# Attention's products of the values: two places of two key tiles in a step instead of four places of one

## The chip, the cores and the metric

The kernel runs on one core of a Trainium2 chip. The metric is the time of one execution on the device in microseconds (us), the median of several runs.

## The reference

One layer of gated cross-attention and a mixture of experts, in float32, on 8 sequences of 512 tokens with 1024 features. Only the attention is touched by the change. With 32 heads of 32 features in 8 groups (4 heads share the keys and values of a group):

```
scores = einsum('bgrqd,bgkd->bgrqk', q, k) / sqrt(32)
scores = where(causal_mask, -inf, scores); scores = where(padding_mask, -inf, scores)
w      = softmax(scores, axis=-1)
out    = einsum('bgrqk,bgkd->bgrqd', w, v)
x      = x + tanh(g) * (out @ Wo.T + bo)
```

Before it stand a layer norm and the projections of queries, keys and values, and behind it a router and experts (34 segments of weights over tiles of 128 tokens), which take the second two thirds of the time.

## The kernel before

The program is a sequence of stages, each a block in which every engine runs its own instruction stream and meets the others by semaphores. `attention` (from L549 on) has 64 steps, one for each sequence and group. A step has four heads, r = 0 to 3. Queries are split into four tiles of 128, n = 0 to 3, keys into four tiles of 128, kt = 0 to 3. The loops over steps are unrolled by four (`in_fours`): one pass of the hardware loop is four steps.

What each engine does for a head:

- TensorE (PE), `scores` L751: one product of 97 rows of queries and keys for each query tile, into one of three PSUM buffers s1 (`BANK`). The product may start when VectorE has read what the buffer held before: three products earlier as a rule (`REUSE`); the last tile of the step's fourth head takes buffer 1, which waits for the product only two before it.
- VectorE (DVE), `masked` L708: adds the mask, scales, takes the minimum of the row, and writes the tile to SBUF (sm, a ring of four heads).
- ScalarE (ACT), `exponentials` L651: exp, with the sum of the row.
- VectorE, `invert` L714: 1/sum for the head's four tiles. GpSimd (POOL), `normalise` L629: multiplies by it.
- TensorE, `transposes` L762: four transposes for each key tile, into tp[0] (kt 0, 1) and tp[1] (kt 2, 3). The first of a head waits for GpSimd and for ScalarE's copy of tp[0] of the head before, that of kt 2 for VectorE's copy of tp[1].
- ScalarE `left_keys` L659 copies tp[0], VectorE `right_keys` L720 copies tp[1], both into pt, which holds the transposed weights of four heads, in two buffers for even and odd steps.
- TensorE, `values` L773: for one key tile kt, one product for each of the four heads, 32 columns of the array each (`tile_position`), which accumulate in the PSUM buffer pv. In float32 each is two weight loads and two matmuls, so a key tile is 8 of each. ScalarE `values_out` L665 copies pv when all four key tiles are in, at the first head of the next step after two of its exponentials, and `store` L670 sends it out.

The engines work at different heads at the same time. In block r of step i, TensorE makes the scores of the head three ahead, interleaved with the transposes of head r (a score, then a key tile's four transposes, four times), and then the values of the step before. VectorE in block r inverts the head one ahead, copies tp[1] of head r - 1, and then masks the head three ahead. ScalarE in block r does the exponentials of the head two ahead and then copies tp[0] of head r. GpSimd normalises the head one ahead. SyncE loads the next queries and keys, and the next values when the values of an earlier step are consumed (`load_values`, which waits for a multiple of four key tiles). In steps 0 to 3, ScalarE and GpSimd also split the weights of the output projection.

Of the kernel before, what the change touches and what calls it, by code (L numbers as in the profile page):

```python
# [75 lines left out]
def after(eng, sem, count):  # L76

    if not (isinstance(count, int) and count <= 0):
        eng.wait_ge(sem, count)
# [14 lines left out]
def in_fours(eng, n, body):  # L94


    for slot in range(4):
        body(slot, 0, slot)
    with eng.Fori(1, n // 4 - 1) as j:
        for slot in range(4):  # L100
            body(j * 4 + slot, j, slot)
    for slot in range(4):
        body(n - 4 + slot, n // 4 - 1, slot)


def within(i, n):

    return not isinstance(i, int) or 0 <= i < n
# [227 lines left out]
class AttentionLoads:  # L336


    D3, ROWS, RING = 3 * HD, 3 * HD + 1, 4
# [209 lines left out]
def attention(nc, first, o_cols, wo_t, w):  # L549

    with ExitStack() as ctx:
        t = Tools(nc, ctx, "a")
        ticks = t.sem("ticks")
        STEPS = BATCH * GROUPS
        RING = first.RING
# [30 lines left out]
        def item(i, r, ahead):  # L586

            return (i, r + ahead) if r + ahead < HPG else (i + 1, r + ahead - HPG)

        with nc.Block() as block:  # L590
            @block.sync
            def _(sp):
                def load(i, quarter, slot):

                    after(sp, s1_ready, (i - 1) * NQ)
                    carry(sp, ticks)
                    first.queries_and_keys(sp, i, (quarter + slot // RING) // 2, slot % 2)

                def load_values(i, slot):
                    after(sp, pv_ready, (i - (RING - 1)) * ST)  # L600
                    carry(sp, ticks)
                    first.values(sp, i, slot % RING)

                def load_weights(c):
                    sp.dma_start(w_raw[:, c % 2, :], wo_t[c * P:(c + 1) * P, :]).then_inc(w_in[c % 2], 16)

                for c in range(2):
                    load_weights(c)

                def step(i, quarter, slot):  # L610
                    if within(i + 2, STEPS):
                        load(i + 2, quarter, slot + 2)
                        load_values(i + 2, slot + 2)
                    for r in range(HPG):
                        c = chunk(i, r)
                        if c is not None and c + 2 < KC:
                            sp.wait_ge(w_lo, c + 1)
                            load_weights(c + 2)
                in_fours(sp, STEPS, step)
# [125 lines left out]
            @block.tensor  # L745
            def _(pe):
                def scores(i, r, slot, n):

                    q = r * ST + n
                    after(pe, s1_least, i * NQ + (q + 1 - REUSE[q]))  # L750
                    nc.tensor.matmul(s1[BANK[q]][:, :], qs[slot % 2][:, r, n * P:(n + 1) * P], ks[slot % 2][:, :],  # L751
                                     start=True, stop=True).then_inc(s1_ready, 1)

                def transposes(i, r, kt):

                    if kt == 0:
                        pe.wait_ge(p_norm, i * NQ + (r * ST + ST))
                        after(pe, pt_left, i * HPG + r)
                    elif kt == 2:
                        after(pe, pt_right, i * HPG + r)  # L760
                    for n in range(ST):
                        done = nc.tensor.transpose(tp[kt // 2][:, kt % 2, n * P:(n + 1) * P],  # L762
                                                   sm[r][:, n, kt * P:(kt + 1) * P], ident[:, :])
                    if kt % 2 == 1:
                        done.then_inc(tp_ready, 1)

                def values(i, quarter, slot, kt):
                    pe.wait_ge(pt_left if kt < 2 else pt_right, i * HPG + HPG)
                    if kt == 0:
                        pe.wait_ge(v_in[slot % RING], quarter * 16 + 16)  # L770
                        after(pe, pv_out, i)
                    for r in range(HPG):
                        done = nc.tensor.matmul(pv[r * HD:(r + 1) * HD, :], vs[slot % RING][:, kt, :],  # L773
                                                pt[slot % 2][:, kt, r, :], start=kt == 0, stop=kt == ST - 1,
                                                tile_position=(0, r * HD))
                    done.then_inc(pv_ready, 1)

                pe.wait_ge(s_id, 2)
                pe.wait_ge(qk_in[0], 112)
                for r in range(3):  # L780
                    for n in range(ST):
                        scores(0, r, 0, n)

                def step(i, quarter, slot):
                    for r in range(HPG):
                        k, head = item(i, r, 3)
                        if r == 1 and within(i + 1, STEPS):
                            pe.wait_ge(qk_in[(slot + 1) % 2], (quarter * 2 + (slot + 1) // 2) * 112 + 112)
                        for n in range(ST):
                            if within(k, STEPS):  # L790
                                scores(k, head, slot if r == 0 else slot + 1, n)
                            transposes(i, r, n)
                        if within(i - 1, STEPS):
                            values(i - 1, quarter + (slot - 1) // RING, slot - 1, r)
                    if not within(i + 1, STEPS):
                        for kt in range(ST):
                            values(i, quarter, slot, kt)
                in_fours(pe, STEPS, step)


# [287 lines left out]
class Opening:  # L1088
# [3 lines left out]
    PARTS, RING = KC + FC, 4  # L1092
# [605 lines left out]
```

## Time and profile before

| | |
|---|---|
| median of 3 runs | 5895.67 us (5888.12 to 5895.7) |
| the profiled execution | 5889.11 us, its span 5887.6 us |
| TensorE matmul busy | 5733.9 us, 97% of the span |
| TensorE weight load, VectorE, ScalarE, GpSimd busy | 78%, 51%, 37%, 26% |
| attention's first product and last product of values | 606.85 us and 1637.3 us |
| attention's passes of four steps in its steady part | 12 from 750.07 to 1510.81 us, 63.4 us each |

Busy shares are a mean over stages. In attention, TensorE, VectorE and ScalarE are each busy over 97% of the time; behind it, in the experts, TensorE alone is. A matmul's end in the profile is a model, and so the weight loads (PEld), which come one for each matmul, are the better marks of where TensorE's stream stands.

### The profile page before, as it was taken

What the parts mean: (1) busy time and instruction counts of PE and PEld (TensorE: products, weight loads), DVE (VectorE), ACT (ScalarE), POOL (GpSimd) and SP (SyncE); (2) the same over time, 40 slices, a digit from 0 to 9 for tenths busy, and PEclk for the clock granted to TensorE, in tenths of its full rate; (3) what the DMA queues carried; (4) which work ended last, traced back from release to release, by engine and by line L of the source; (5) the groups of instructions that cost most, each with busy time, mean ns of one, the idle gap of its engine ahead of it and who ended that gap; (6) DMA issues with size and microseconds to landing.
All of it is one profiled execution on the core that took longest, in us unless ns stands there. A gap on an engine that the chain in (4) does not pass through costs nothing.

```text
span 5887.6 us, 95266 instructions
## 1 busy us (share of the span) xinstructions
PE 5733.9 (97%) x29977; PEld 4619.5 (78%) x29978; DVE 2984.5 (51%) x5176; ACT 2182.0 (37%) x4142; POOL 1504.6 (26%) x1944
## 2 busy tenths in 40 slices
PE   8999899999999959999999999999999999999998
PEld 7879666666678848888888888888888888888887
DVE  5433899999967762223333333333333333335545
ACT  2222899999922221112333333323233222321110
POOL 0012766666634432221000000000000000002322
PEclk9999999999999979999999999999999999999999
DMA  4345333333344434523444444434344334335655
GB/s 153 133 156 155 96 84 87 81 82 87 76 142 150 156 119 164 182 93 119 147 146 142 146 146 143 143 120 154 118 148 142 114 135 142 132 116 198 212 208 192
DMA packets 319724, 803.68 MB, mean 137 GB/s; under 512 B 68688, under 2 KB 112376, under 8 KB 318816
## 3 DMA queue, kind: packets, MB, share of 16 engines
q1 hardware_dynamic: 196032, 385.56, 21.1%
q0 software_dynamic: 65808, 223.14, 11.4%
q10 hardware_dynamic: 57744, 193.49, 8.6%
q8 instruction: 42, 0.69, 0.0%
q14 instruction: 98, 0.80, 0.0%
HBM read 595.83 MB, written 231.39 MB: 141 GB/s over the span
## 4 chain that ended last, share of the span: by engine, by line
PE 63%; DVE 0%; DMA 0%; ACT 0%; issue 0%; POOL 0%; ACTq 0%; DVEq 0%; POOLq 0%
PE e_gu L115 13%; PE e_gu L113 13%; PE e_gu L114 13%; PE e_y_ps L115 6%; PE e_y_ps L114 6%; PE e_y_ps L113 6%; PE e_xt_ps L1582 3%; PE e_at_ps L1620 2%; DVE e_y_out L1544 0%; DMA e_base<-base_rows 0%; DVE e_y_out L1535 0%; DVE e_xt_lo L128 0%; DVE e_act L1554 0%; ACT e_act L1482 0%; ACT e_xt_hi L1451 0%
## 5 line engine op out<-in xcount | busy, mean ns | idle before, releaser
L1554 DVE TENSOR_TENSOR e_act<-e_act,e_gu 128x512 f32<-128x512 f32 x209 | 143.5, 687 | 1385.1 <-ACT e_act L1482 1385.1
L629 POOL TENSOR_SCALAR a_sm<-a_sm,a_rsum 128x512 f32<-128x512 f32 x1024 | 690.9, 694 | 305.5 <-DVE a_rsum L714 305.4
L651 ACT ACTIVATE a_sm<-a_sm,a_least 128x512 f32<-128x512 f32 x1024 | 737.4, 744 | 21.6 <-issue 20.1
L1482 ACT ACTIVATE e_act<-e_gu 128x512 f32<-128x512 f32 x209 | 124.7, 597 | 1646.2 <-PE e_gu L115 1646.2
L708 DVE CUSTOM_DVE_ANT_0 a_sm<-a_s,first_ms 128x512 f32<-128x512 f32 x1024 | 686.3, 691 | 21.5 <-PE a_s L751 15.7
L113 PE MATMUL e_y_ps<-e_w_hi,e_at_hi 128*128 128x512 f32 x1672 | 669.8, 401 | 7.3 <-DVE e_at_lo L128 7.3
L113 PE MATMUL e_gu<-e_w_hi,e_xt_hi 128*128 128x512 f32 x1712 | 675.8, 395 | 0.0
L115 PE MATMUL e_gu<-e_w_lo,e_xt_hi 128*128 128x512 f32 x1712 | 667.7, 390 | 0.0
L114 PE MATMUL e_gu<-e_w_hi,e_xt_lo 128*128 128x512 f32 x1712 | 667.0, 390 | 0.0
L115 PE MATMUL e_y_ps<-e_w_lo,e_at_hi 128*128 128x512 f32 x1672 | 653.9, 391 | 0.0
L114 PE MATMUL e_y_ps<-e_w_hi,e_at_lo 128*128 128x512 f32 x1672 | 652.7, 390 | 0.0
L113 PE MATMUL e_gu<-opening_w_hi,e_xt_hi 128*128 128x512 f32 x1632 | 645.5, 396 | 1.9 <-DVE e_xt_lo L128 1.9
L115 PE MATMUL e_gu<-opening_w_lo,e_xt_hi 128*128 128x512 f32 x1632 | 637.5, 391 | 0.0
L114 PE MATMUL e_gu<-opening_w_hi,e_xt_lo 128*128 128x512 f32 x1632 | 636.8, 390 | 0.0
L762 PE MATMUL a_tp<-a_ident,a_sm 128*128 128x128 f32 x4096 | 617.8, 273 | 13.4 <-POOL a_sm L629 7.7
L1404 POOL COPY e_index<-e_tokens 128x1 int32 x145 | 36.4, 251 | 2249.8 <-PE e_xt_ps L1582 2249.8
L762 PEld LDWEIGHTS a_tp<-a_ident,a_sm 128*128 128x128 f32 x4096 | 509.8, 140 | 96.1 <-POOL a_sm L629 11.6
L751 PE MATMUL a_s<-first_ks,first_qs 97*128 97x512 f32 x1024 | 501.6, 492 | 7.0 <-POOL a_ident L122 6.2
L115 PEld LDWEIGHTS e_gu<-e_w_lo,e_xt_hi 128*128 128x128 f32 x1712 | 321.3, 188 | 67.7
L114 PEld LDWEIGHTS e_gu<-e_w_hi,e_xt_lo 128*128 128x128 f32 x1712 | 321.8, 188 | 64.0
L751 PEld LDWEIGHTS a_s<-first_ks,first_qs 97*128 97x128 f32 x1024 | 194.8, 190 | 225.4 <-DVE a_least L708 210.4
L113 PEld LDWEIGHTS e_gu<-e_w_hi,e_xt_hi 128*128 128x128 f32 x1712 | 321.6, 188 | 63.6
(214 smaller groups left out, 10309.8 us busy)
## 6 DMA issues: line engine op xcount, KB each, us to landing
opening_raw<-in_w SPq DMA_DIRECT2D x408, 512.0 KB, 4.9
y_rows<-e_y_out ACTq DMA_DIRECT2D x145, 512.0 KB, 2.6
first_qs<-q_parts SPq DMA_DIRECT2D x192, 256.0 KB
q_parts<-first_qs POOLq DMA_DIRECT2D x64, 512.0 KB, 2.9
opening_x<-h_rows POOLq DMA_DIRECT2D x64, 512.0 KB, 5.1
e_base<-base_rows ACTq DMA_DIRECT2D x64, 512.0 KB, 6.4
y_rows<-h_rows SPq DMA_DIRECT2D x48, 512.0 KB, 4.6
q_x_in<-in_x SPq DMA_DIRECT2D x32, 512.0 KB, 3.5
```

The costliest lines, as they stand in the source:

```text
L113: nc.tensor.matmul(out, a[0], b[0], start=first, stop=False)
L114: nc.tensor.matmul(out, a[1], b[0], start=False, stop=False)
L115: return nc.tensor.matmul(out, a[0], b[1], start=False, stop=last)
L629: nc.gpsimd.tensor_scalar(sm[r][:, n, :], sm[r][:, n, :], rsum[:, r, n:n + 1], 1.0, ALU.mult, ALU.mult).then_inc(p_norm, 1)
L651: nc.scalar.activation(sm[r][:, n, :], sm[r][:, n, :], ACT.Exp, bias=least[:, r, n:n + 1], scale=-1.0, accum_out=total[:, r, n:n + 1]).the ...
L708: nc.vector.tensor_tensor_reduce(out=sm[r][:, n, :], in0=s1[BANK[r * ST + n]][:, :], in1=ms[:, n, :], scale=-SCALE, scalar=3.0e38, op0=ALU ...
L751: nc.tensor.matmul(s1[BANK[q]][:, :], qs[slot % 2][:, r, n * P:(n + 1) * P], ks[slot % 2][:, :], start=True, stop=True).then_inc(s1_ready, 1)
L762: done = nc.tensor.transpose(tp[kt // 2][:, kt % 2, n * P:(n + 1) * P], sm[r][:, n, kt * P:(kt + 1) * P], ident[:, :])
L1482: nc.scalar.activation(act_sb[:, :], gu[:, 0, :], ACT.Silu).then_inc(silu_ready, 1)
L1554: nc.vector.tensor_tensor(act_sb[:, :], act_sb[:, :], gu[:, 1, :], ALU.mult).then_inc(act_ready, 1)
L1582: done = nc.tensor.transpose(xt_ps[:, c, :], x[:, c * P:(c + 1) * P], ident[:, :])
L1620: done = nc.tensor.transpose(at_ps[:, c, :], act_sb[:, c * P:(c + 1) * P], ident[:, :])
```

## The change

On TensorE, the values of the step before are taken at the blocks r = 1 (key tiles 0 and 1) and r = 3 (key tiles 2 and 3). At r = 0 and r = 2 the next block's scores follow the transposes at once. Nothing else is changed: the same instructions in another order on this one engine, the same waits before them, and the other engines' streams are as they were.

```diff
                             transposes(i, r, n)
-                        if within(i - 1, STEPS):
-                            values(i - 1, quarter + (slot - 1) // RING, slot - 1, r)
+                        if r % 2 == 1 and within(i - 1, STEPS):
+                            for kt in range(r - 1, r + 1):
+                                values(i - 1, quarter + (slot - 1) // RING, slot - 1, kt)
```

## Rows read from the trace of the kernel before

**Rows 1.** The page's first part: busy time and share of each engine.

```profile
PE 5733.9 (97%) x29977; PEld 4619.5 (78%) x29978; DVE 2984.5 (51%) x5176; ACT 2182.0 (37%) x4142; POOL 1504.6 (26%) x1944
```

**Rows 2.** Windows: start:end, length, busy of PE, PEld, DVE, ACT, POOL, clock, DMA.

```profile
813.54:876.95 63.41, 62.95 (x450) 41.55 (x448) 62.26 (x161) 61.74 (x149) 43.12 (x65) 1.00 0.36 83
...
750.07:1510.81 760.74, 755.98 (x5377) 499.06 (x5375) 747.82 (x1921) 740.96 (x1777) 518.31 (x769) 1.00 0.35 84
```

**Rows 3.** Waits of ScalarE, 640 to 1640 us (total, times, longest).

```profile
ACT a_sm L651 <- issue: 20.1, 12, 1.8
```

**Rows 4.** Timeline of ScalarE (start us, us, ...): the first and last such pause.

```profile
750.07 0.72 ACT L651 ACTIVATE a_sm<-a_sm,a_least 128x512 f32<-128x512 f32 x1 [1.83 <-issue]
...
1510.81 0.73 ACT L651 ACTIVATE a_sm<-a_sm,a_least 128x512 f32<-128x512 f32 x1 [1.57 <-issue]
```

**Rows 5.** Timeline of ScalarE: its tp[0] copies at r = 0, 1 and next r = 0.

```profile
1022.52 1.01 ACT L659 COPY a_pt<-a_tp 128x1024 f32<-128x1024 f32 x1
...
1026.25 1.01 ACT L659 COPY a_pt<-a_tp 128x1024 f32<-128x1024 f32 x1
...
1037.91 1.02 ACT L659 COPY a_pt<-a_tp 128x1024 f32<-128x1024 f32 x1
```

**Rows 6.** Timeline of PEld: a step's first block, and the next blocks' starts.

```profile
1019.58 0.19 PEld L751 LDWEIGHTS a_s<-first_ks,first_qs 97*128 97x128 f32 x1 [0.84 <-DVE a_least L708]
...
1020.25 0.19 PEld L751 LDWEIGHTS a_s<-first_ks,first_qs 97*128 97x128 f32 x1
...
1020.93 0.19 PEld L751 LDWEIGHTS a_s<-first_ks,first_qs 97*128 97x128 f32 x1
...
1021.70 0.19 PEld L751 LDWEIGHTS a_s<-first_ks,first_qs 97*128 97x128 f32 x1
...
1022.57 0.16 PEld L773 LDWEIGHTS a_pv<-a_pt,first_vs 128*32 128x32 f32 x8 [0.17 <-issue]
1023.56 0.19 PEld L751 LDWEIGHTS a_s<-first_ks,first_qs 97*128 97x128 f32 x1 [0.84 <-DVE a_least L708]
...
1035.24 0.19 PEld L751 LDWEIGHTS a_s<-first_ks,first_qs 97*128 97x128 f32 x1 [0.84 <-DVE a_least L708]
```

**Rows 7.** Timeline of VectorE in the same block, and two masks back to back.

```profile
1004.73 0.69 DVE L708 CUSTOM_DVE_ANT_0 a_sm<-a_s,first_ms 128x512 f32<-128x512 f32 x1
...
1005.34 0.69 DVE L708 CUSTOM_DVE_ANT_0 a_sm<-a_s,first_ms 128x512 f32<-128x512 f32 x1
...
1020.95 0.69 DVE L708 CUSTOM_DVE_ANT_0 a_sm<-a_s,first_ms 128x512 f32<-128x512 f32 x1
...
1022.39 0.69 DVE L708 CUSTOM_DVE_ANT_0 a_sm<-a_s,first_ms 128x512 f32<-128x512 f32 x1
...
1023.10 1.20 DVE L720 COPY a_pt<-a_tp 128x1024 f32<-128x1024 f32 x1
1024.28 0.69 DVE L708 CUSTOM_DVE_ANT_0 a_sm<-a_s,first_ms 128x512 f32<-128x512 f32 x1
```

**Rows 8.** Timeline at the end of the stage: values back to back, weight loads.

```profile
1634.73 0.15 PEld L773 LDWEIGHTS a_pv<-a_pt,first_vs 128*32 128x32 f32 x4 [0.28 <-issue]
1635.16 0.16 PEld L773 LDWEIGHTS a_pv<-a_pt,first_vs 128*32 128x32 f32 x4 [0.27 <-issue]
```

**Rows 9.** Timeline: the transpose that waits for ScalarE after its pause.

```profile
1007.12 0.99 ACT L659 COPY a_pt<-a_tp 128x1024 f32<-128x1024 f32 x1
...
1008.16 0.42 PEld L762 LDWEIGHTS a_tp<-a_ident,a_sm 128*128 128x128 f32 x4 [0.63 <-ACT a_pt L659]
```

**Rows 10.** Timeline: second key tile's transposes in block r = 1, and GpSimd.

```profile
1023.38 2.71 POOL L629 TENSOR_SCALAR a_sm<-a_sm,a_rsum 128x512 f32<-128x512 f32 x4 [1.29 <-DVE a_rsum L714]
...
1024.58 0.60 PE L762 MATMUL a_tp<-a_ident,a_sm 128*128 128x128 f32 x4
```

**Rows 11.** Timeline at the stage's end: ScalarE's copy right behind the last values.

```profile
1632.34 1.06 PE L773 MATMUL a_pv<-a_pt,first_vs 128*32 128x512 f32 x8
...
1633.57 0.59 ACT L665 COPY a_o_out<-a_pv 128x512 f32<-128x512 f32 x1 [0.89 <-PE a_pv L773]
```

## The prediction, made before the changed kernel was run

> **What bounds the kernel now.** The page's first part comes first: TensorE is busy for 97% of the span, the others for half or less [rows 1]. That is a mean over stages, so I read the one stage that the change touches. Windows over attention's loop passes [rows 2] show PE, DVE and ACT all near full: of a pass of 63.41 us they are busy 62.95, 62.26 and 61.74. Three engines in balance means that the busy shares don't say which of them sets the pace; their idle time does. The view of waits says that ScalarE, of 640 to 1640 us, stands still for 20.1 us in 12 pauses that wait for nothing the profile shows [rows 3], one in each pass of four steps (one more, of 1.5, is put down to VectorE), 1.6 to 1.8 us long [rows 4], and next to nothing else. Between the pauses it runs without a gap: from the tp[0] copy of one step's first head to the next one's it takes 1037.91 - 1022.52 = 15.39 us, and 3.73 from head to head (1026.25 - 1022.52) [rows 5]. Four steps and one pause are 4 x 15.39 + 1.7 = 63.3 us, and the passes take 760.74 / 12 = 63.40. So **ScalarE sets the pace**. TensorE left alone takes 1035.24 - 1019.58 = 15.66 us for a step [rows 6], 62.6 for four, and the 0.8 that is missing to 63.4 is what it loses behind ScalarE's pause: a transpose that starts 0.63 us late, right when the late copy of tp[0] ends [rows 9]. TensorE is thus second by about 1%, and both have almost no reserve.
>
> **What the change removes.** A place of values costs TensorE: from the last score's weight load to that of the values 1022.57 - 1021.70 = 0.87 us, and from there to the next score's 0.99, call it 1.00 [rows 6]. Scores follow each other at 0.675 us with their transposes between, so a place adds 0.87 + 1.00 - 0.675 = 1.19 us. How much does a second key tile at the same place cost? The nearest row is the stage's end, where four key tiles run back to back: four weight loads each 0.43 us [rows 8], and a key tile has eight, so 0.86. I take it, since it is the same instruction in the same succession; the upper bound is all that a place's matmuls last, 1.06 [rows 11], and the lower one also 0.86, as the same array columns are in use. A double place costs 1.19 + 0.86 = 2.05 instead of 2.38, so TensorE's own work falls by 0.33 a pair of heads, 0.66 a step, some 40 us in the 60 steps from the fifth on.
>
> The Trainium skill, page TensorEngine Tiling (Array Packing), section Tiling Modes, says that changing the tiling mode drains TensorE. By that rule the change halves the drains; the 0.17 us ahead of each values' load and the 0.84 behind it [rows 6] agree with it. It speaks for the change, and by it alone the kernel would get faster, a rival below.
>
> **What it moves.** The blocks are no longer equal: TensorE's even block (r = 0, 2) is 4 x 0.675 = 2.70 us long, the odd one 2.70 + 2.05. VectorE's work is still equal from head to head: four masks at 0.61 back to back (1005.34 - 1004.73), then 1.89 us from the last mask's start over invert and tp[1] copy to the next mask (1024.28 - 1022.39) [rows 7], 3.72 in all. Now its 1.2 us copy falls beside the 1.19 us place of values. After an even block nothing stands there, so TensorE runs into VectorE, by two waits: the fourth score needs the buffer of the first one of its block masked, and the third key tile's transposes need the tp[1] copy. I walk one pair, zero at the even block's first score load:
>
> 1. fourth score's load: 3 x 0.675 = 2.02.
> 2. its mask: 0.69 later, as 1022.39 - 1021.70 [rows 6, 7]: 2.71. VectorE could be there by 0.69 + 3 x 0.61 = 2.52, so it waits for TensorE.
> 3. invert, copy, and the odd block's first mask, 1.89 later: 4.60. TensorE has been through that block's scores 1 to 3 by 2.70 + 1.35 = 4.05 and stands.
> 4. the odd block's fourth score: 0.75 after the mask of the buffer's earlier use, as 1021.70 - 1020.95 [rows 6, 7]: 5.35. (The tp[1] copy ends at 4.61 and allows the third transposes at 4.66, 0.56 us of them, so 5.2: beside it.)
> 5. the values' load, 0.87 later: 6.22; the next pair's first score, 1.00 + 0.86 later: 8.08.
>
> VectorE is ready for that pair's first mask at 4.60 + 3 x 0.61 + 1.89 = 8.32, and the score is ready at 8.77, so the next pair begins as this one did. In block r = 0 the last score waits for the mask of two scores before, which costs 0.09 (0.77 instead of 0.675 in rows 6, now as then): 8.17. A step is 8.08 + 8.17 = 16.25 us, against TensorE's 15.66 and ScalarE's 15.39. The copies' gain of 0.33 a pair is there, and 0.63 of standing (the fourth score at 5.35 instead of 2.70 + 2.02) is laid over it: 0.30 net, as 8.08 - 2 x 3.89.
>
> **ScalarE's pause.** With 16.25 us a step it has 0.86 of reserve, 3.4 in a pass, above its pause of 1.7. But it can't be ahead: the copy of tp[0] at r = 2 waits for the second transposes, which end 1024.58 + 0.60 - 1023.56 = 1.62 after a block's start [rows 10, 6], plus 0.17 to ScalarE (1633.57 against 1632.34 + 1.06) [rows 11]: 8.17 + 1.79 = 9.96. From there, copy r = 3 at 13.69, then 0.9 and two exponentials of 0.71: 16.0, and the copy of the values' sums waits for the double place's end, about 0.25 behind the new step's start, 16.50. So 0.5 of the pause is covered, 1.2 is not. The copy of tp[0] at r = 0 then is 0.47 + 1.42 later, at 3.3 instead of 2.1, the odd block's first transposes at 4.4, and three more scores at 0.56 to 0.68 bring the fourth to 6.25 instead of 5.44: **0.8 us exposed in a pass**. Bounds: 0 and 1.8.
>
> **Others.** GpSimd starts 0.28 us behind VectorE's copy (1023.38 - 1023.10) and needs 2.71 [rows 7, 10]; in the nearest of its four cases, the copy at the odd block's end 0.96 ahead of the next pair's start, it is done at 2.0 where the transposes start at 2.8: nothing, and without that cover each further 0.1 would go straight onto the chain. SyncE's load of values waits for the fourth key tile of a step, which ends at the same block's end as before: nothing, with over a step of reserve. The first key tile's wait for ScalarE's copy of pv moves a block later and only gains. No wait and no DMA is added on any queue. Steps 1 to 3, where ScalarE also casts weights (two casts of about 1 us a step), have ScalarE far behind the chain: nothing. The last step has no scores: within 1 us either way.
>
> **The sum.** A pass becomes 4 x 16.25 + 0.8 = 65.8 us, against 63.4: +2.4, times 15 passes from step 4 on = +36 us. Against the profiled execution's 5889.11 us that gives 5925. That execution lies 6.6 us below the median of the runs shown, 5895.67, whose runs fall at both ends; I add half of that: 5928 us. With the pause hidden whole it is +1.6 x 15 = 24 us, with it exposed whole and 1.06 for a second key tile (+0.2 a pair, +1.6 a pass) +5.0 x 15 = 75 us.
>
> **Rivals.**
> - A, the forecast: the chain through VectorE binds. Chance 0.79, 5902 to 5965 with its bounds.
> - B, ScalarE stays the bound. If VectorE's chain of steps 2 to 4 were 0.2 shorter a pair (a pair at 7.93), ScalarE's 63.4 would hold: no change, 5889 to 5896 us. For it: its idle time is all pauses. Against it: the waits at steps 3 and 4 stand in the code, and 0.75 and 1.89 are measured. 0.15.
> - C, faster: fewer drains count in full. It decides if TensorE's own stream is the bound and the standing at step 4 does not come: 60 x 0.66 = 40 us less, 5849 to 5856 us. That is what the rule of the skill's tiling page, taken alone, would do. Against it: ScalarE has no time to give; it would have to shed its pauses, 1.7 a pass, 25 us in all, for even most of it. 0.04.
> - D, the double place is no cheaper than two single ones (no switch saved): 0.33 more a pair, 2.6 a pass, +75 us, 5967. Against it: the rows of the stage's end. 0.02, within the upper end of the range.
>
> **The numbers.** The likeliest is A, 5928 us. The range 5898 to 5965 leaves out B's larger part, C and the ends, some 2 in 10. 0.2% (12 us) is about what a measurement of this kernel can tell from no change. Faster 0.05, same 0.15, slower 0.80.
>
> **What would show it.** Right: passes of about 65.8 us between ScalarE's pauses; score loads of an odd block with a gap of over a microsecond ahead of the fourth or third (waiting for the mask or the tp[1] copy); 16 values' loads in a place, next score 1.86 us behind the first; ScalarE with about half a microsecond of waiting for the values in each step; VectorE's first mask after a double place waiting for its score by 0.4. Wrong: passes of 63.4 with ScalarE gapless (B), or shorter (C), or a place of 2.3 us (D). The steps of 16.25 would be off if TensorE's even block took longer than 2.70, or if the masks did not follow the scores by 0.69.

## The result and the profile after

| | before | changed |
|---|---|---|
| median, 8 runs each | 5888.24 us | 5913.81 us |
| range | 5886.58 to 5896.37 | 5906.97 to 5916.64 |
| profiled execution's span | 5887.6 us | 5913.0 us |
| last copy of attention's sums starts | 1638.1 us | 1657.0 us |
| pass of four steps, mean of 12 | 63.40 us | 64.38 us |

The changed kernel is slower: ratio 1.0032 (95% interval 1.0024 to 1.0041), about 19 us. Attention itself ends 18.9 us later. The medians (25.6 us apart) and the two profiled spans (25.4) differ by more. The experts' stage, from its first to its last product with `e_w_hi`, takes 3124 us in two of the six traces of kernels that compute the reference and 3131 in four, whatever the order, and of this pair of traces the longer one fell to the changed kernel. So the stage that the change touches is compared below by its own end and by its passes.

Windows over the same 12 passes of the changed kernel (start:end, length, busy of PE, PEld, DVE, ACT, POOL, then clock and DMA), to be set beside [rows 2]:

```profile
752.26:1524.83 772.57, 762.98 (x5380) 506.47 (x5376) 724.44 (x1921) 748.69 (x1776) 517.36 (x768) 1.00 0.32 82
```

The pass has grown from 63.40 to 772.57 / 12 = 64.38 us. PE, by its matmuls, is still busy for 98.8% and seems the bound as ever. The weight loads tell more. The timeline of the changed kernel's weight loads, one pair of heads (r = 2 and 3), then, from 1026.63 on, two waits of the next pair (r = 0 and 1) and the start of the pair after it:

```profile
1018.62 0.19 PEld L751 LDWEIGHTS a_s<-first_ks,first_qs 97*128 97x128 f32 x1 [0.84 <-issue]
...
1020.64 0.19 PEld L751 LDWEIGHTS a_s<-first_ks,first_qs 97*128 97x128 f32 x1
...
1021.32 0.19 PEld L751 LDWEIGHTS a_s<-first_ks,first_qs 97*128 97x128 f32 x1
...
1023.30 0.42 PEld L762 LDWEIGHTS a_tp<-a_ident,a_sm 128*128 128x128 f32 x4 [0.43 <-DVE a_pt L720]
1023.90 0.19 PEld L751 LDWEIGHTS a_s<-first_ks,first_qs 97*128 97x128 f32 x1 [0.19 <-DVE a_least L708]
...
1024.77 0.16 PEld L773 LDWEIGHTS a_pv<-a_pt,first_vs 128*32 128x32 f32 x8 [0.17 <-issue]
1025.23 0.13 PEld L773 LDWEIGHTS a_pv<-a_pt,first_vs 128*32 128x32 f32 x4 [0.30 <-issue]
1025.66 0.13 PEld L773 LDWEIGHTS a_pv<-a_pt,first_vs 128*32 128x32 f32 x4 [0.30 <-issue]
1026.63 0.19 PEld L751 LDWEIGHTS a_s<-first_ks,first_qs 97*128 97x128 f32 x1 [0.84 <-issue]
...
1029.83 0.42 PEld L762 LDWEIGHTS a_tp<-a_ident,a_sm 128*128 128x128 f32 x4 [0.22 <-ACT a_pt L659]
...
1031.38 0.42 PEld L762 LDWEIGHTS a_tp<-a_ident,a_sm 128*128 128x128 f32 x4 [0.30 <-DVE a_pt L720]
...
1034.72 0.19 PEld L751 LDWEIGHTS a_s<-first_ks,first_qs 97*128 97x128 f32 x1 [0.84 <-issue]
```

The even block ends after 1021.32 - 1018.62 = 2.70 us. In the odd one TensorE stands twice, 0.43 us ahead of the third key tile's transposes for VectorE's copy, and 0.19 ahead of the fourth score for the mask, 0.62 in all. The double place takes 1026.63 - 1024.77 = 1.86. The pair takes 8.01, the other one (r = 0, 1) 8.09, the step 1034.72 - 1018.62 = 16.10. At r = 1 TensorE stands a third time, 0.22 ahead of the first transposes for ScalarE's copy of tp[0], but then only 0.30 for VectorE's copy: what it waits for first it needn't wait for later, as the chain through VectorE sets the end. VectorE in the same pair:

```profile
1021.34 0.69 DVE L708 CUSTOM_DVE_ANT_0 a_sm<-a_s,first_ms 128x512 f32<-128x512 f32 x1
...
1022.05 1.19 DVE L720 COPY a_pt<-a_tp 128x1024 f32<-128x1024 f32 x1
1023.16 0.68 DVE L708 CUSTOM_DVE_ANT_0 a_sm<-a_s,first_ms 128x512 f32<-128x512 f32 x1
...
1027.35 0.69 DVE L708 CUSTOM_DVE_ANT_0 a_sm<-a_s,first_ms 128x512 f32<-128x512 f32 x1 [0.46 <-PE a_s L751]
```

Last mask 1021.34, first mask of the next head 1023.16: 1.82 us, over which the pair's chain runs; and after the double place VectorE waits 0.46 for a score. From the view of waits, 700 to 1600 us (engine, line, releaser: us in total, times, longest):

```profile
DVE a_sm L708 <- PE a_s L751: 52.1, 112, 0.5
PEld a_tp L762 <- DVE a_pt L720: 36.8, 99, 0.4
...
PEld a_tp L762 <- ACT a_pt L659: 17.5, 55, 0.7
...
ACT a_sm L651 <- DVE a_least L708: 9.2, 13, 0.8
```

The two engines now wait for each other once a pair. Before, VectorE had no such wait in these 900 us. ScalarE's 13 pauses, 20.1 us for twelve in [rows 3] and 1.5 for the one put down to VectorE, have shrunk to 9.2 in all: by 0.95 a pass, where the prediction had 0.5. (The view names VectorE's mask as what ended it, but that mask was long done: see the rows at the loop's end below.)

### The profile page after: what moved, and what is told of

The parts are those of the page before. It is cut to its first block, busy times and chain, and to the rows that moved or that the text cites. A ratio compares the mean times of both kernels' runs of the same rounds, so it can differ in the third digit from the quotient of the medians.

```text
span 5913.0 us, 95265 instructions
## 1 busy us (share of the span) xinstructions
PE 5748.7 (97%) x29976; PEld 4627.8 (78%) x29978; DVE 2955.1 (50%) x5176; ACT 2190.4 (37%) x4142; POOL 1504.8 (25%) x1944
## 4 chain that ended last, share of the span: by engine, by line
PE 63%; DVE 0%; DMA 0%; ACT 0%; issue 0%; POOL 0%; ACTq 0%; DVEq 0%; POOLq 0%
PE e_gu L113 13%; PE e_gu L115 13%; PE e_gu L114 13%; PE e_y_ps L115 6%; PE e_y_ps L113 6%; PE e_y_ps L114 6%; PE e_xt_ps L1583 3%; PE e_at_ps L1621 2%; DVE e_y_out L1545 0%; DMA e_base<-base_rows 0%; DVE e_y_out L1536 0%; DVE e_xt_lo L128 0%; DVE e_act L1555 0%; ACT e_act L1483 0%; ACT e_xt_hi L1452 0%
## 5 line engine op out<-in xcount | busy, mean ns | idle before, releaser
L708 DVE CUSTOM_DVE_ANT_0 a_sm<-a_s,first_ms 128x512 f32<-128x512 f32 x1024 | 668.0, 689 | 77.7 <-PE a_s L751 73.2
L115 PEld LDWEIGHTS e_y_ps<-e_w_lo,e_at_hi 128*128 128x128 f32 x1672 | 314.1, 188 | 69.9
```

The costliest lines, as they stand in the source:

```text
L115: return nc.tensor.matmul(out, a[0], b[1], start=False, stop=last)
L708: nc.vector.tensor_tensor_reduce(out=sm[r][:, n, :], in0=s1[BANK[r * ST + n]][:, :], in1=ms[:, n, :], scale=-SCALE, scalar=3.0e38, op0=ALU ...
```

## The experiments

Two theories were to be told apart. **Theory 1** in its first part: the changed order is held by the pair's chain (last mask, invert, copy of tp[1], first mask, fourth score), and what the double places save is real and hidden. In its second: ScalarE's pause comes from the way back of its loop, is no fixed cost, and TensorE's own stream, not ScalarE's work, limits the order of before. The rivals are in each expectation. Where a kernel halves a copy, its tokens reach the experts in 208 tiles instead of 209, which alone takes 17 to 18 us off the whole (the experts' stage is 3107 or 3113 us instead of 3124 or 3131); those six kernels are therefore compared by attention alone. Its first score starts between 604.9 and 606.9 us in these traces, so its ends compare to within 2 us, and the passes are the finer measure.

**VectorE's copy halved, order of before, and changed order.** Key tile 3's share is replaced by key tile 2's in both.

```diff
-                    nc.vector.tensor_copy(pt[slot % 2][:, 2:4, r, :], tp[1][:, :, :]).then_inc(pt_right, 1)
+                    nc.vector.tensor_copy(pt[slot % 2][:, 2, r, :], tp[1][:, 0, :]).then_inc(pt_right, 1)
...
-                                                pt[slot % 2][:, kt, r, :], start=kt == 0, stop=kt == ST - 1,
+                                                pt[slot % 2][:, min(kt, 2), r, :], start=kt == 0, stop=kt == ST - 1,
```

> The order of before, with VectorE's copy of tp[1] halved (it moves only key tile 2; the products of the values read that tile twice, for key tiles 2 and 3, so one key tile's share of the output is left out). Theory 1 (the changed order is held by the chain last mask, invert, copy, first mask, fourth score, and the order of before is not): before is held by TensorE's 15.66 us a step and ScalarE's loop-back, so a pass of four steps stays 63.4 us and the time within 3 us of before. Theory 2 (VectorE's work bounds both orders): about 0.5 us a head less, 30 us a 15 passes and more, faster by 0.5% or over.

> The changed order, with VectorE's copy of tp[1] halved in the same way (the same share of the output left out). Theory 1: the copy is in the chain of each pair, which shortens it from 8.05 to 7.5-7.6 us; TensorE's step would be 15.1, ScalarE's gapless 15.39 a step is then the bound, and a pass takes 61.6 to 62.2 us instead of 64.4: faster than before by 18 to 28 us, and faster than the order of before with the same halved copy by as much, since the cheaper double places now count. Theory 2 (the change is slower for the double places themselves, or for ScalarE's pause): a pass stays at 64 us or above, slower than before.

The 12 passes of the changed order with the halved copy, windows as above:

```profile
748.54:1495.48 746.94, 731.07 (x5380) 504.83 (x5376) 624.52 (x1920) 740.84 (x1776) 520.11 (x769) 1.00 0.34 85
```

That is 62.25 us a pass, against 760.72 / 12 = 63.39 with the same halved copy in the order of before. Attention ends at 1622.4 and 1636.4 us. Half a microsecond off one copy is worth nothing in the order of before and 2.1 us a pass in the changed one, which thereby becomes the faster of the two by 14.0 us. ScalarE is then busy 740.84 of 746.94, the next bound, as expected. The gain fell short of what was expected: 15.7 us against the kernel before and 14.0 against the same halved copy, not 18 to 28. That the changed order hangs on this copy is shown, and so is that VectorE's work did not bound the order of before.

**Both copies halved.** In addition:

```diff
-                    nc.scalar.copy(pt[slot % 2][:, 0:2, r, :], tp[0][:, :, :]).then_inc(pt_left, 1)
+                    nc.scalar.copy(pt[slot % 2][:, 0, r, :], tp[0][:, 0, :]).then_inc(pt_left, 1)
...
-                                                pt[slot % 2][:, min(kt, 2), r, :], start=kt == 0, stop=kt == ST - 1,
+                                                pt[slot % 2][:, kt // 2 * 2, r, :], start=kt == 0, stop=kt == ST - 1,
```

> The order of before, with both copies into pt halved, VectorE's and ScalarE's (key tiles 0 and 2 only; the products of the values read each twice, so the share of key tiles 1 and 3 is left out). TensorE's stream alone is left as the bound. Theory 1: 15.65 us a step, 62.6 a pass, plus 0 to 0.4 of ScalarE's loop-back: 6 to 12 us faster than before. Theory 2 (VectorE or ScalarE bound the order of before by their work): a pass under 61 us.

> The changed order, with both copies into pt halved in the same way. Theory 1: neither VectorE's nor ScalarE's work holds TensorE, so the cheaper places show in full: 15.0 to 15.1 us a step, 60.2 to 60.8 a pass, some 40 us faster than before and some 30 to 35 us faster than the order of before with the same halved copies. Theory 2 (a double place saves nothing, 0.33 us a pair is a misreading): no difference between the two orders with halved copies.

Order of before, then changed order, 12 passes each, and under each the weight loads that start r = 0, r = 2 and the next r = 0:

```profile
746.15:1501.83 755.68, 754.47 (x5378) 499.27 (x5376) 650.03 (x1920) 678.41 (x1777) 521.05 (x769) 1.00 0.34 84
...
1013.42 0.19 PEld L751 LDWEIGHTS a_s<-first_ks,first_qs 97*128 97x128 f32 x1 [0.84 <-DVE a_least L708]
...
1021.30 0.19 PEld L751 LDWEIGHTS a_s<-first_ks,first_qs 97*128 97x128 f32 x1 [0.84 <-DVE a_least L708]
...
1029.10 0.19 PEld L751 LDWEIGHTS a_s<-first_ks,first_qs 97*128 97x128 f32 x1 [0.84 <-DVE a_least L708]
```

```profile
746.03:1477.21 731.18, 725.89 (x5380) 508.05 (x5376) 624.42 (x1920) 668.09 (x1776) 519.56 (x769) 1.00 0.34 87
...
1005.63 0.19 PEld L751 LDWEIGHTS a_s<-first_ks,first_qs 97*128 97x128 f32 x1 [0.84 <-issue]
...
1013.26 0.19 PEld L751 LDWEIGHTS a_s<-first_ks,first_qs 97*128 97x128 f32 x1 [0.84 <-issue]
...
1020.73 0.19 PEld L751 LDWEIGHTS a_s<-first_ks,first_qs 97*128 97x128 f32 x1 [0.84 <-issue]
```

62.97 and 60.93 us a pass; attention ends at 1628.6 and 1601.4, 27.2 us apart. So rival C's gain exists: eight places fewer a pass save 2.04 us, 0.26 each. Both the pass (60.2 to 60.8 expected) and the gap (30 to 35 us expected) fell a little short. Part of it is that ScalarE's pause still holds TensorE once a pass, and more so in the changed order (9.6 us of waiting for its copies ahead of transposes against 5.3, over 700 to 1600 us). In the undisturbed step shown, the pair r = 2 and 3 goes from 7.80 to 7.47 us, which is the 0.33 of the prediction, and the pair r = 0 and 1 from 7.88 to 7.63, 0.25; why that pair gains less was not pursued. The Trainium skill, page TensorEngine Tiling (Array Packing), section Tiling Modes, says that a change of tiling mode drains TensorE; the direction of this pair agrees. That the saving is this drain, and not some other cost of a place, no run here shows.

**ScalarE's copy alone halved.**

```diff
-                    nc.scalar.copy(pt[slot % 2][:, 0:2, r, :], tp[0][:, :, :]).then_inc(pt_left, 1)
+                    nc.scalar.copy(pt[slot % 2][:, 0, r, :], tp[0][:, 0, :]).then_inc(pt_left, 1)
...
-                                                pt[slot % 2][:, kt, r, :], start=kt == 0, stop=kt == ST - 1,
+                                                pt[slot % 2][:, kt if kt > 1 else 0, r, :], start=kt == 0, stop=kt == ST - 1,
```

> The order of before, with ScalarE's copy of tp[0] alone halved (it moves only key tile 0; the products of the values read that tile twice, so key tile 1's share of the output is left out). Theory 1: TensorE's 15.66 a step remain, the late copy after ScalarE's loop-back comes 0.4 us earlier: a pass of 62.9 to 63.1 us, as with both copies halved; attention 5 to 10 us shorter than before. Theory 2 (ScalarE's work sets the pace of before): 0.4 us a head less, a pass of 61 us or under.

> The changed order, with ScalarE's copy of tp[0] alone halved in the same way. Theory 1 (the pair's chain runs through VectorE's copy only, ScalarE's is beside it): nothing changes, a pass of 64.3 to 64.4 us as in the changed kernel, so that the order of before with the same halved copy is 20 to 25 us faster in attention. Theory 2 (any copy of tp holds TensorE in the odd block): a pass near 62.3 us, as with VectorE's copy halved.

62.94 us a pass in the order of before, 64.35 in the changed one (1519.00 - 746.78 over 12); attention ends at 1626.9 and 1651.0 (one expected gap of 20 to 25: 24.1). ScalarE's copy is not in the changed order's chain, though TensorE waited for it once a step. And 0.4 us a head less of ScalarE's work, 1.7 a step, gave the order of before only 0.46 a pass: ScalarE's work did not set its pace.

**ScalarE's stream written out**, in both orders:

```diff
-                in_fours(act, STEPS, step)
+                for i in range(STEPS):
+                    step(i, i // 4, i % 4)
```

> The order of before, with ScalarE's attention stream written out for all 64 steps, so that its hardware loop and its way back after every four steps are gone. Theory 1 (ScalarE's pause belongs to the way back of its loop, and costs the order of before the 0.76 us by which 63.40 exceeds four TensorE steps of 15.66): no pauses, a pass of 62.6 to 62.7 us, attention 10 to 12 us shorter, faster by 0.2%. Theory 2 (the pause comes from elsewhere, or ScalarE's work of 61.6 plus its pause is the bound and TensorE follows): either no change, or a pass of 61.6 us and 27 us faster.

> The changed order, with ScalarE's attention stream written out in the same way. Theory 1 (in the changed order the pause is covered by the 0.6 us for which TensorE stands in each odd block, and costs nothing): a pass stays at 64.3 to 64.4 us, four pair-chains of 8.01 and four of 8.09; the time within 3 us of the changed kernel, thus 29 us behind the order of before written out. Theory 2 (the pause is exposed as the prediction had it, 0.8 us a pass): 12 us faster than the changed kernel.

Timeline of ScalarE in the order of before, written out: the copies of the sums of two steps that lie 48 steps apart.

```profile
781.34 0.59 ACT L665 COPY a_o_out<-a_pv 128x512 f32<-128x512 f32 x1
...
1534.78 0.59 ACT L665 COPY a_o_out<-a_pv 128x512 f32<-128x512 f32 x1
```

753.44 / 12 = 62.79 us a pass, and no pauses are left. Attention ends at 1630.4, 7.7 us earlier, less than the 10 to 12 expected: three of four steps take 15.67, the fourth still 15.78 to 15.80. The whole is 5882.26 us, ratio 0.9984 (0.9975 to 0.9993), the fastest kernel here that computes the reference. The changed order, written out, has passes of 64.39 us, ends attention at 1656.9 and takes 5911.58 us, ratio 1.0031 (1.0019 to 1.0042): nothing, as theory 1 had it. The pause costs the order of before 0.6 us a pass and the changed order nothing, where the prediction had 0.8 for each.

**Double places at r = 0 and r = 2.**

```diff
-                        if r % 2 == 1 and within(i - 1, STEPS):
-                            for kt in range(r - 1, r + 1):
+                        if r % 2 == 0 and within(i - 1, STEPS):
+                            for kt in range(r, r + 2):
```

> Double places at the heads r = 0 and r = 2 in place of r = 1 and r = 3. Theory 1 (the pair's chain runs over the buffer that a block's fourth score waits for: in block r = 0 that is the mask of the block's second score, not of its first, 0.61 us later): the pair that ends with block r = 0 takes 8.6 us, the other 8.0, a step 16.6, a pass 66.5 us, attention 48 to 55 us longer than before. Theory 2 (uneven blocks cost what they cost, wherever the double places stand): a pass of 64.4 us as in the changed kernel, 19 us longer than before.

Weight loads, block r = 0 with its double place, then the pair that ends with r = 2:

```profile
1004.87 0.19 PEld L751 LDWEIGHTS a_s<-first_ks,first_qs 97*128 97x128 f32 x1 [0.80 <-DVE a_least L708]
...
1007.59 0.19 PEld L751 LDWEIGHTS a_s<-first_ks,first_qs 97*128 97x128 f32 x1 [0.84 <-issue]
...
1012.88 0.19 PEld L751 LDWEIGHTS a_s<-first_ks,first_qs 97*128 97x128 f32 x1 [0.19 <-DVE a_least L708]
...
1015.60 0.19 PEld L751 LDWEIGHTS a_s<-first_ks,first_qs 97*128 97x128 f32 x1 [0.84 <-issue]
```

The fourth score waits 0.80 in block r = 0, whose buffer waits for the block's second mask, and 0.19 in block r = 2: 0.61 apart, one mask. The pair that ends with r = 2 takes 1015.60 - 1007.59 = 8.01, as a pair of the changed kernel does. A pass is (1555.92 - 752.54) / 12 = 66.95 us, attention 52.1 us longer than before, the whole 5946.64 us, ratio 1.0091 (1.0076 to 1.0107). The buffers decide, not the unevenness alone. (The 0.45 a pass above the walk was not pursued; ScalarE's pause is long again there.)

**All four key tiles at r = 3.**

```diff
-                        if r % 2 == 1 and within(i - 1, STEPS):
-                            for kt in range(r - 1, r + 1):
+                        if r == 3 and within(i - 1, STEPS):
+                            for kt in range(ST):
```

> All four key tiles of the values in one place, at head r = 3. Theory 1 (chain, walked with the durations of the changed kernel's trace: three blocks paced by mask, invert, copy, mask, then a place of 1.00 + 3 x 0.86 us): a step of 17.1 us, a pass of 68.5, attention 75 to 85 us longer than before. Theory 2 (fewer changes between the two kinds of products is what counts): TensorE's stream falls by another 0.33 us a step against the changed kernel, a pass below 64.4.

```profile
1002.44 0.19 PEld L751 LDWEIGHTS a_s<-first_ks,first_qs 97*128 97x128 f32 x1 [0.84 <-issue]
...
1015.96 0.16 PEld L773 LDWEIGHTS a_pv<-a_pt,first_vs 128*32 128x32 f32 x8 [0.17 <-issue]
...
1019.53 0.19 PEld L751 LDWEIGHTS a_s<-first_ks,first_qs 97*128 97x128 f32 x1 [0.84 <-issue]
```

A step of 1019.53 - 1002.44 = 17.09 us against 17.12 walked, a place of 3.57 against 3.58, (1581.01 - 761.28) / 12 = 68.31 us a pass; attention is 84.6 us longer than before, the whole 5980.82 us, ratio 1.0146 (1.0131 to 1.0162). Fewer places, slower still.

## Why the prediction went wrong in size

The side and the mechanism held: the kernel is slower, through the chain of a pair over VectorE. The size did not. 36 us were summed, against the profiled execution's own time (5928 us in all, where the median came out at 5913.81), and attention grew by 18.9. Two terms of the sum failed: the pause of ScalarE, and step 3 of the walk. Point by point:

- **Even block 2.02 to the fourth score, 2.70 in all; score to mask 0.69; mask to dependent score 0.75; 0.87 to the values; 1.00 + 0.86 for the double place.** Measured 2.02, 2.70, 0.70, 0.74, 0.87, 1.86.
- **Step 3 of the walk, 1.89 us from the last mask to the next first mask, was mis-sized.** It is 1.82. The row it came from, 1022.39 to 1024.28 [rows 7], looked like VectorE at full speed because no idle stood there; but the score for that next mask had loaded at 1023.56 [rows 6], and 0.69 later is 1024.25. The duration was set by TensorE, not by VectorE. 0.07 a pair is 0.6 us a pass of the 1.4 that was too much.
- **ScalarE's pause, 0.8 us exposed in a pass, was wrong: it is 0.** The prediction took 1.7 us as a fixed length. The pause is what is left of a fixed delay that starts elsewhere. Timeline of the kernel before at a loop's end (TensorE's second key tile at r = 3, ScalarE's copy, the first exponential after):

```profile
1000.35 0.60 PE L762 MATMUL a_tp<-a_ident,a_sm 128*128 128x128 f32 x4
...
1001.15 1.07 ACT L659 COPY a_pt<-a_tp 128x1024 f32<-128x1024 f32 x1
...
1003.80 0.73 ACT L651 ACTIVATE a_sm<-a_sm,a_least 128x512 f32<-128x512 f32 x1 [1.58 <-issue]
```

and of the changed one (with the mask that this exponential needs, and the transposes of r = 1 that wait for ScalarE):

```profile
1006.26 0.60 PE L762 MATMUL a_tp<-a_ident,a_sm 128*128 128x128 f32 x4
...
1007.08 0.68 DVE L708 CUSTOM_DVE_ANT_0 a_sm<-a_s,first_ms 128x512 f32<-128x512 f32 x1
...
1008.06 0.99 ACT L659 COPY a_pt<-a_tp 128x1024 f32<-128x1024 f32 x1
...
1009.68 0.72 ACT L651 ACTIVATE a_sm<-a_sm,a_least 128x512 f32<-128x512 f32 x1 [0.62 <-DVE a_least L708]
...
1014.04 0.42 PEld L762 LDWEIGHTS a_tp<-a_ident,a_sm 128*128 128x128 f32 x4 [0.53 <-ACT a_pt L659]
```

From the end of those transposes to that exponential it is 1003.80 - 1000.95 = 2.85 and 1009.68 - 1006.86 = 2.82 us, though the copy between them starts 0.20 after the transposes in the one and 1.20 in the other. At this loop's end it is 2.82 with VectorE's copy halved in the order of before, 2.83 in the changed order, 3.00 and 2.86 with both halved. Over the 13 loop's ends from 750 us on of each of the ten kernels with the loop it is 2.80 to 3.12, while the copy starts anywhere from 0.13 to 1.36 after the transposes. The mask that the profile names for the changed kernel's wait ended at 1007.08 + 0.68 = 1007.76, 1.9 us before the exponential, and with the loop written out the wait is gone. We infer that ScalarE's stream gets past the copy's wait when the transposes are done, takes some 2.8 us to come round, and that the copy runs meanwhile. In the changed order ScalarE is a microsecond behind at that point, so the delay is mostly covered. What is left makes TensorE wait 0.53 us at 1014.04, but the pair around it still takes 1018.62 - 1010.54 = 8.08 us, as TensorE would have stood for VectorE anyway.

- **"ScalarE sets the pace" in the first part was a misreading** of gapless rows and a sum that fitted (4 x 15.39 + 1.7 = 63.3). Writing its loop out brought 62.79, near TensorE's 62.6, not the 61.6 of its work. Rival B leaned on the same reading. What was right there is that TensorE stands behind the loop's end once a pass.
- **With the pause at nothing** the prediction's own terms give 24 us, and with step 3 right 16. Written out, the two orders differ by 64.39 - 62.79 = 1.60 us a pass; the loop's 0.6, which the changed order no longer pays, brings that to the 0.98 measured.
- **15 passes of equal loss** was rough: 12 passes lost 11.8 us, the start 2.2, and the end 4.9, where before has no pause to lose and a step went from 15.66 to 16.07.
- **Cheaper places, 0.33 a pair,** came to 0.33 and 0.25 in the two pairs of a step where they could be seen, 0.26 over a whole pass, and were wholly covered in the changed kernel, as foreseen: 0.62 of standing against the 0.63 walked.
- **Nothing from GpSimd, SyncE, and the wait for pv**: none of them shows in the waits of TensorE.

## What to carry to other kernels

Work that one engine does in equal portions beside another's is also cover: bunching it makes it cheaper in itself and takes the cover from every second copy, so walk one period with the buffers' waits before counting what is saved. A duration taken between two starts belongs to whichever engine was late; look for the other end before using it as a price. An idle time on one engine is not a cost of fixed size either: find when its cause starts, and see whether the change moves the engine against it.

## What the runs showed of the hardware that was not expected

- Where ScalarE's hardware loop of four steps began again, its first exponential started 2.80 to 3.12 us after the transposes that the last copy before it waits for, in ten kernels; only what outlasts the work already handed to the engine showed as idle, from 0.46 us (VectorE's copy halved, changed order) to 2.37 us (both copies halved, order of before). Writing the loop out removed the idle time. That it is the fetch of instructions was not tried.
- The weight loads of 32-column products followed each other at 0.43 us for each group of four, two groups to a key tile, at the stage's end [rows 8] and in a double place alike. Places of one, two and four key tiles took 1.00, 1.86 and 3.57 us to the next score: here each key tile after the first cost 0.86.
- TensorE's matmuls were 98.8% busy over passes in which it stood 0.62 us a pair. The Trainium skill, page Trainium Kernel Development and Optimization, section Performance Expectations, warns that matmul busy time is a bad metric for how close a kernel is to its limit (roofline), and the trace agrees: the weight loads' gaps showed the standing.
